# Image loads of the gate stage: by part over all 128 partitions, whole chunks, no half chunks on TensorE

## The chip, the cores and the metric

The kernel runs on the 8 NeuronCores of one Trainium2 chip, one image of the batch on each core. The metric is the device time in microseconds of the slowest core. The time before the change is the median of three runs, 1661.17 us.

## What is computed

The reference has two layers. The first one gates: it convolves the image (512 channels, 128 x 128) with a grouped 3 x 3 filter of stride 2, two input channels to one output channel, clusters the 256 output channels of image 0 (k-means, 10 iterations), averages each image's output over the clusters, fits a mixture of two Gaussians to the averages (10 iterations), and makes one gate a cluster from it. The second one upsamples the gated output, adds the image, filters up, bends (leaky ReLU) and filters down. Cut to what this change touches:

```python
x = conv_general_dilated(sx, w_down, window_strides=(2, 2), padding=((1, 1), (1, 1)), feature_group_count=256)
labels = _kmeans_labels(scaled(x[0]))            # clusters of the channels, from image 0 alone
v5 = einsum('bchw,ck->bkhw', x, soh / counts)    # every image's mean over each cluster
mu, var = _gmm_fit(v5)                           # then a sigmoid gate for each cluster
pre_up = gate[:, :, None, None] * x + x
```

## The kernel before, in words

There are two blocks that run one after the other. `clusters_and_means` (the gate stage) does the convolution, the k-means and the cluster means. `mixture_and_resample` does the mixture, the gate and the whole second layer; nothing of it is changed.

Every core needs the convolution of two images in the gate stage: image 0 (`x_first`), on which the clusters rest, and its own (`x_own`). Each is 512 x 128 x 128 floats, 32 MiB. An image is taken in 8 chunks (`CHUNKS`) of 16 input rows, which give 8 output rows (`CROWS`), so there are 16 chunks (`ALL`), numbered `t` or `k`. A chunk goes into one of three buffers, `rows[b]`, of shape 128 partitions x 4 parts (`PARTS`) x 17 row slots (`SLOTS`) x 128. Input channel a*256 + c*64 + p is held in partition a*64 + p (`ROW_TILE` is 64), part c. Slot 0 is the last input row of the chunk before, copied by POOL (`copy_edge`, L291 to L297); slots 1 to 16 are the chunk's own rows.

The loads are issued by SP (`load_half`, L257 to L264): for each chunk two halves h of 8 rows, and for each half two DMAs, one for a = 0 (partitions 0 to 63) and one for a = 1 (partitions 64 to 127), each with all four parts: 64 partitions x 4 parts x 4 KB = 1 MB. A half has its own semaphore (`loaded[b][h]`). The loop on SP (L271 to L277) waits, from chunk 3 on, for the convolution of chunk t-3 (`conv_mm`) ahead of half 0, and for the edge row of chunk t-2 (`edge_copied`) ahead of half 1. Behind chunk 0 it issues the filter loads; behind all chunks the loads of `wc_all` and, as each quarter of the own image is ready, the stores of `own_px` to `conv_dram` (L283 to L287).

TensorE convolves a chunk in 9 groups g (the taps), each of 8 matmuls: 4 parts x 2 halves of the partitions, 64 rows of the array by 32 columns, 512 output elements each (`conv_group`, L334 to L358). The program names 72 matmuls a chunk; in the records each is two passes, 144. Group 0 waits for the load of the chunk, group 6 for its edge row. Chunks 0 and 15 are done by halves (`conv_by_halves`, L364): all 9 groups on output rows 0 to 3, then all 9 on rows 4 to 7, so that the work on the first half waits for the first half alone. Its moving operand is 256 wide.

For image 0, TensorE goes on with the transposes (L374) and the Gram matrix (L385) of the chunk before. Then comes the k-means (L426 to L439), a chain between DVE and TensorE, into which the groups of chunks 8 to 11 are laid (`own_groups`). Chunks 12 to 14 follow, between the statistics of the clusters and the cluster means (`means_of`), then chunk 15, the last means, and the block ends. ScalarE takes each convolved chunk out of PSUM, DVE takes minima and maxima.

Of the kernel before, what the change touches and what calls it, by code (L numbers as in the profile page):

```python
# [31 lines left out]
CROWS = 8  # L32
CHUNKS = HO // CROWS
CHUNK_PX = CROWS * WO
SLOTS = 2 * CROWS + 1
PARTS = 4
PART_OUT, ROW_TILE = P // PARTS, 64
GROUPS = 9
ROW_BUFS = 3
# [54 lines left out]
def build(nc, x_first, x_own, w_down, w_conv, w_up, bias, up_filter, down_filter, consts, out):  # L94
    at = constants()[1]
    ctx = ExitStack()
    with ctx:
# [33 lines left out]
        ALL = 2 * CHUNKS  # L131

        def clusters_and_means(soh, data, own_px):

            with ExitStack() as own:
                def sb(name, shape, dt=F32):
                    return own.enter_context(nc.sbuf_tensor(name, shape, dt))

                def sem(name):
                    return own.enter_context(nc.semaphore(name))  # L140

                xx = sb("xx", [P, CB, PX])
                rows = [sb(f"rows{i}", [P, PARTS, SLOTS, W]) for i in range(ROW_BUFS)]
# [54 lines left out]
                small_loaded = sem("small_loaded")  # L198
                wc_loaded = sem("wc_loaded")
                filter_step = sem("filter_step")  # L200
                loaded = [[sem(f"loaded{b}_{h}") for h in range(2)] for b in range(ROW_BUFS)]
                weights_ready = sem("weights_ready")
                conv_mm = sem("conv_mm")
                shift_ready = sem("shift_ready")
# [41 lines left out]
                def edges(t):  # L246

                    return t - t // CHUNKS
# [5 lines left out]

                @block.sync
                def _(sp):
                    def load_half(t, h):  # L257

                        k, b = t % CHUNKS, t % ROW_BUFS
                        src = (x_first, x_own)[t // CHUNKS].rearrange("(a c p) h w -> a p c h w", a=2, c=PARTS)  # L260
                        lo = 1 + CROWS * h
                        for a in range(2):
                            sp.dma_start(rows[b][ROW_TILE * a:ROW_TILE * (a + 1), :, lo:lo + CROWS, :],
                                         src[a, :, :, 2 * CROWS * k + lo - 1:2 * CROWS * k + lo - 1 + CROWS, :]).then_inc(loaded[b][h], 16)  # L264

                    with nc.allow_non_contiguous_dma(reason="a few small weights"):
                        for a in range(2):
                            sp.dma_start(taps_in[ROW_TILE * a:ROW_TILE * (a + 1)],
                                         w_down.rearrange("(a c m) i h w -> a (m i) c (h w)", a=2, c=PARTS)[a]).then_inc(consts_loaded, 16)
                    sp.dma_start(cst[:], consts[:, 0:n_small]).then_inc(consts_loaded, 16)  # L270
                    for t in range(ALL):  # L271
                        if t >= ROW_BUFS:
                            sp.wait_ge(conv_mm, t - ROW_BUFS + 1)
                        load_half(t, 0)
                        if t >= ROW_BUFS:
                            sp.wait_ge(edge_copied, edges(t - ROW_BUFS + 1))
                        load_half(t, 1)  # L277
                        if t == 0:
                            sp.dma_start(up_f[:], up_filter.rearrange("(o t) -> o t", o=1).to_broadcast([P, FT])).then_inc(small_loaded, 16)
                            sp.dma_start(down_f[:], down_filter.rearrange("(o t) -> o t", o=1).to_broadcast([P, FT])).then_inc(small_loaded, 16)  # L280
                            sp.dma_start(filter_at[:].rearrange("p k o -> p (k o)"), consts[:, n_small:n_small + 2 * UH]).then_inc(small_loaded, 16)
                    sp.dma_start(wc_all[:].rearrange("p k n -> p (k n)"), w_conv.rearrange("k n -> (k n)").rearrange("(o t) -> o t", o=1).to_broadcast([P, K * N])).then_inc(wc_loaded, 16)
                    for q in range(NQ):  # L283
                        sp.wait_ge(own_ready, 2 * CB * (q + 1))
                        for cb in range(CB):
                            sp.dma_start(conv_dram[cb * P:(cb + 1) * P, q * QPX:(q + 1) * QPX],
                                         own_px[:, cb, q * QPX:(q + 1) * QPX]).then_inc(conv_stored, 16)  # L287

                @block.gpsimd
                def _(pool):  # L290
                    def copy_edge(t):  # L291

                        b = (t - 1) % ROW_BUFS
                        pool.wait_ge(loaded[b][1], 16 * 2 * ((t - 1) // ROW_BUFS + 1))
                        if t >= ROW_BUFS:
                            pool.wait_ge(conv_mm, t - ROW_BUFS + 1)
                        nc.gpsimd.tensor_copy(rows[t % ROW_BUFS][:, :, 0, :], rows[b][:, :, SLOTS - 1, :]).then_inc(edge_copied, 1)  # L297

                    def filter_done(k, t):

                        return 1 + k * (2 * FT - 1) + 2 * t + 1

                    def add_tap(k, t):
                        acc = (up_t[:], down_t[:].rearrange("p j o -> p (j o)"))[k]
                        if t >= 3 or k and t:
                            pool.wait_ge(filter_step, filter_done(k, t - 2) if t >= 2 else filter_done(0, FT - 1))
                        nc.gpsimd.tensor_scalar(one_tap[t % 2][:] if t else acc, filter_at[:, k, :], float(t), (up_f, down_f)[k][:, t:t + 1],
                                                ALU.is_equal, ALU.mult).then_inc(filter_step, 1)
                        if t:
                            pool.wait_ge(filter_step, filter_done(k, t) - 1)  # L310
                            nc.gpsimd.tensor_tensor(acc, acc, one_tap[t % 2][:], ALU.add).then_inc(filter_step, 1)

                    for t in range(1, ALL):
                        if t % CHUNKS:
                            copy_edge(t)
                        if t == 1:
                            pool.wait_ge(small_loaded, 16 * 3)
                            nc.gpsimd.tensor_scalar(up_f[:], up_f[:], 2.0, None, ALU.mult).then_inc(filter_step, 1)
                            pool.wait_ge(filter_step, 1)
                        if t <= 6:  # L320
                            for i in range(4 * (t - 1), 4 * t):
                                add_tap(*divmod(i, FT))
                        if t == 6:
                            pool.wait_ge(filter_step, filter_done(1, FT - 1))
                            nc.gpsimd.tensor_copy(up_h[:], up_t[:]).then_inc(filter_step, 1)
                            nc.gpsimd.tensor_copy(down_h[:], down_t[:]).then_inc(filter_step, 1)
                            pool.wait_ge(filter_step, filter_done(1, FT - 1) + 2)
                            nc.gpsimd.tensor_tensor(up_l[:], up_t[:], up_h[:].bitcast(F32), ALU.subtract).then_inc(filter_step, 1)
                            nc.gpsimd.tensor_tensor(down_l[:], down_t[:], down_h[:].bitcast(F32), ALU.subtract).then_inc(filter_step, 1)
                    pool.wait_ge(filter_step, filter_done(1, FT - 1) + 4)  # L330

                @block.tensor
                def _(pe):
                    def conv_group(k, g, r_lo=0, r_hi=CROWS):  # L334

                        b, top = k % ROW_BUFS, k % CHUNKS == 0
                        kh, kw = (1, 2, 0)[g // 3], (1, 0, 2)[g % 3]
                        if g == 0:
                            for h in range(r_lo * 2 // CROWS, r_hi * 2 // CROWS):
                                pe.wait_ge(loaded[b][h], 16 * 2 * (k // ROW_BUFS + 1))  # L340
                            if r_lo == 0:
                                if k - 2 >= CHUNKS:
                                    pe.wait_ge(own_ready, 2 * (k - 1 - CHUNKS))
                                elif k >= 2:
                                    pe.wait_ge(xx_ready, 2 * (k - 1))
# [14 lines left out]
                    def conv_chunk(k):  # L360
                        for g in range(GROUPS):
                            conv_group(k, g)

                    def conv_by_halves(k):  # L364
                        for h in range(2):
                            for g in range(GROUPS):
                                conv_group(k, g, h * CROWS // 2, (h + 1) * CROWS // 2)

                    def own_groups(g0, g1):

# [22 lines left out]
                        mm.then_inc(gram_mm, 1)  # L393

                    pe.wait_ge(weights_ready, 1)
                    conv_by_halves(0)
                    for k in range(1, CHUNKS):
                        conv_chunk(k)
                        transposes(k - 1)
# [87 lines left out]
                    turn_means(1)  # L487
                    means_of(4)
                    means_of(5)
                    conv_by_halves(ALL - 1)  # L490
                    turn_means(2)
                    means_of(6)
                    means_of(7)
# [767 lines left out]
```

## Time and profile before

| what | value |
|---|---|
| median of the runs | 1661.17 us (1660.74, 1661.17, 1682.07) |
| the profiled execution, own time | 1661.22 us |
| its span, slowest core (core 7) | 1659.2 us |
| spans of the 8 cores | 1653.1 to 1659.2 us |
| last convolution of the gate stage ends | 332.5 us |
| first matmul of `mixture_and_resample` | 337.18 us |

The span is the time from the first to the last instruction of a core. The engines are PE (TensorE), PEld (its weight loads), DVE, ACT, POOL and SP. In tables by stretch, "DMA share" is the mean busy share of the core's 16 DMA engines, and GB/s what they moved together. "PEclk" is the clock that TensorE was granted: 1.00 is 2.4 GHz and 0.50 is 1.2 GHz.

### The profile page before, as it was taken

To read this page: it belongs to the slowest core of one execution; us is meant where nothing else is said; L and a number is where in the kernel's file an instruction comes from. 1 tells how busy PE (TensorE), PEld (TensorE's weight loads), DVE (VectorE), ACT (ScalarE), POOL (GpSimd) and SP (SyncE) were. 2 spreads that over 40 slices of the span, in tenths; PEclk is the share of its full clock that TensorE was granted. 3 is DMA by queue.
4 is the path that set the end of the run, shared out by engine and by line. 5 is a ranking of instruction groups with operands and counts; after the bars stand their busy time and mean duration, and the time that the engine had idled before them with its cause. 6 is when DMAs were issued, how large, how long until landed. Compare 5 with 4: busy or idle time off the path is not lost.

```text
span 1659.2 us, 32578 instructions; the slowest of 8 cores (1653.1 to 1659.2 us)
## 1 busy us (share of the span) xinstructions
PE 1453.4 (88%) x11835; PEld 1243.1 (75%) x11835; DVE 985.5 (59%) x2059; ACT 823.8 (50%) x1683; POOL 612.3 (37%) x967
## 2 busy tenths in 40 slices
PE   3576796711399999999999999999999999999998
PEld 1233442310399999999999999999999999999998
DVE  1111341068666676666676667666667666766665
ACT  0000001011266666666666666666666666666665
POOL 1332000001244444444444444444444444444441
PEclk9788798855599999999999999999999999999999
DMA  9999999940022222221222222222222222222101
GB/s 186 216 217 219 218 203 218 244 122 0 0 55 55 55 55 61 76 70 55 55 57 66 55 55 55 60 74 73 55 56 56 67 55 55 55 59 74 48 27 39
DMA packets 120621, 145.98 MB, mean 88 GB/s; under 512 B 20624, under 2 KB 86160, under 8 KB 120464
## 3 DMA queue, kind: packets, MB, share of 16 engines
q1 hardware_dynamic: 120464, 143.90, 36.6%
q8 instruction: 96, 1.57, 0.4%
q14 instruction: 61, 0.50, 0.1%
HBM read 106.14 MB, written 37.75 MB: 87 GB/s over the span
## 4 chain that ended last, share of the span: by engine, by line
PE 73%; issue 3%; DVE 3%; ACT 0%; POOL 0%; DVEq 0%; POOLq 0%
PE bank L983 28%; PE twin L961 11%; PE bank L993 11%; PE bank L971 11%; PE twin L971 11%; PE bank L931 2%; DVE prod L1137 0%; DVE maha L1124 0%; DVE sums L1141 0%; DVE wdiff L1120 0%; ACT sq L1020 0%; DVE diff L1111 0%; PE bank L948 0%; POOL lift L904 0%; DVE top L1135 0%
## 5 line engine op out<-in xcount | busy, mean ns | idle before, releaser
L983 PE MATMUL bank<-down_t,leaky 128*128 128x128 f32 x4096 | 498.3, 275 | 0.2 <-DVE leaky L1199 0.2
L983 PEld LDWEIGHTS bank<-down_t,leaky 128*128 128x128 f32 x4096 | 479.1, 191 | 0.6 <-issue 0.3
L911 POOL TENSOR_TENSOR x_l<-x_sum,x_h 128x256 fp32r<-128x256 f32 x256 | 187.4, 732 | 683.5 <-ACT x_h L1041 683.5
L1199 DVE SCALAR_TENSOR_TENSOR leaky<-twin,slope_t 128x512 f32<-128x512 f32 x256 | 177.1, 692 | 309.7 <-ACT slope_t L1054 309.7
L1047 ACT ACTIVATE dn_h<-bank 128x512 fp32r<-128x512 f32 x256 | 153.4, 599 | 304.5 <-PE bank L983 304.5
L1206 DVE TENSOR_TENSOR up_l<-twin,up_h 128x512 fp32r<-128x512 f32 x256 | 177.0, 691 | 64.9 <-ACT up_h L1035 35.2
L1190 DVE SCALAR_TENSOR_TENSOR x_sum<-lift,coef,img 128x128 f32<-128x128 f32 x512 | 190.6, 412 | 0.0
L1035 ACT ACTIVATE up_h<-twin 128x512 fp32r<-128x512 f32 x256 | 153.2, 599 | 61.2 <-PE twin L961 57.9
L1199 DVE SCALAR_TENSOR_TENSOR leaky<-bank,slope_t 128x512 f32<-128x512 f32 x256 | 177.2, 692 | 0.6 <-ACT slope_t L1054 0.6
L1212 DVE TENSOR_TENSOR dn_l<-bank,dn_h 128x512 fp32r<-128x512 f32 x256 | 174.3, 681 | 1.6 <-ACT dn_h L1047 1.6
L1054 ACT ACTIVATE slope_t<-bank 128x512 f32<-128x512 f32 x256 | 153.4, 599 | 28.2 <-PE bank L971 0.7
L1054 ACT ACTIVATE slope_t<-twin 128x512 f32<-128x512 f32 x256 | 152.9, 597 | 26.4 <-PE twin L971 2.7
L961 PE MATMUL twin<-up_h,x_h 128*128 128x256 f32 x512 | 157.3, 307 | 2.7 <-POOL x_l L911 2.7
L993 PE MATMUL bank<-dn_h,down_h 128*128 128x256 f32 x512 | 145.2, 284 | 0.7 <-DVE dn_l L1212 0.7
L993 PE MATMUL bank<-dn_l,down_h 128*128 128x256 f32 x512 | 144.9, 283 | 0.0
L961 PE MATMUL twin<-up_h,x_l 128*128 128x256 f32 x512 | 144.6, 282 | 0.0
L961 PE MATMUL twin<-up_l,x_h 128*128 128x256 f32 x512 | 144.5, 282 | 0.0
L993 PE MATMUL bank<-dn_h,down_l 128*128 128x256 f32 x512 | 143.5, 280 | 0.0
L885 POOL TENSOR_TENSOR img<-img,bias_all 128x512 f32<-128x512 f32 x128 | 132.9, 1038 | 12.6 <-DMA img<-in_x_own 12.6
L353 PE MATMUL twin<-rows,conv_wts 64*32 64x512 f32 (+7 forms) x1296 | 86.2, 673 | 51.8 <-issue 29.7
L971 PE MATMUL twin<-up_h 128*128 128x512 f32 x256 | 122.2, 477 | 1.4 <-DVE up_l L1206 1.4
L353 PE MATMUL bank<-rows,conv_wts 64*32 64x512 f32 (+3 forms) x1296 | 84.0, 656 | 42.5 <-issue 25.0
(218 smaller groups left out, 2366.9 us busy)
## 6 DMA issues: line engine op xcount, KB each, us to landing
rows<-in_x_first SPq DMA_DIRECT2D x32, 1024.0 KB, 35.1
rows<-in_x_own SPq DMA_DIRECT2D x32, 1024.0 KB, 34.1
out<-res SPq DMA_DIRECT2D x64, 512.0 KB, 3.6
conv_dram<-own_px SPq DMA_DIRECT2D x8, 512.0 KB, 21.0
low<-conv_dram SPq DMA_DIRECT2D x32, 128.0 KB, 4.0
img<-in_x_own SPq DMA_DIRECT2D x32, 0.5 KB, 7.6
cst<-in_consts SPq DMA_DIRECT2D x1, 447.0 KB, 5.6
filter_at<-in_consts SPq DMA_DIRECT2D x1, 256.0 KB, 22.5
```

Of the source, the lines that this page charges most:

```text
L353: mm = pe.matmul(acc[PART_OUT * c:PART_OUT * (c + 1), r0:r_hi, w0:], conv_wts[ROW_TILE * a:ROW_TILE * (a + 1), c, 3 * kh + kw, :], rows[b] ...
L911: nc.gpsimd.tensor_tensor(x_l[u % 3][:], x_sum[u % 3][:], x_h[u % 3][:].bitcast(F32), ALU.subtract).then_inc(x_low, 1)
L961: mm = pe.matmul(u1_acc[:, i * UH:(i + 1) * UH], part[u % 3][:, i, :], filt[:], start=(n == 0), stop=(n == 2))
L971: mm = pe.matmul(u2_acc[k][:], filt[:, k * P:(k + 1) * P], part[u % 2][:], start=(n == 0), stop=(n == 2))
L983: mm = pe.matmul(d1_acc[u % 2][:, at:at + W], leaky[u % 2][k][:, i, j * P:(j + 1) * P], down_t[:, k, :], start=(k == j == i == 0), stop=(k ...
L993: mm = pe.matmul(d2_acc, filt[:, j, :], part[u % 3][:, j, :], start=(j == n == 0), stop=(j == 1 and n == 2))
L1047: nc.scalar.activation(dn1_h[u % 3][:].rearrange("p j w -> p (j w)"), d1_acc[u % 2][:], ACT.Copy).then_inc(d1_high, 1)
L1054: nc.scalar.activation(slope_t[k][:], u2_acc[k][:], ACT.Copy, scale=SLOPE * GAIN).then_inc(slope_out, 1)
L1190: ins = v.scalar_tensor_tensor(out=x_sum[u % 3][:, i, :], in0=lift[q % 2][:, n, :], scalar=coef[:, c:c + 1], in1=img[q % IMGS][:, 2 * n + ...
L1199: v.scalar_tensor_tensor(out=leaky[u % 2][k][:].rearrange("p i h -> p (i h)"), in0=u2_acc[k][:], scalar=GAIN, in1=slope_t[k][:], op0=ALU.m ...
L1206: v.tensor_tensor(up1_l[u % 2][:], u1_acc[:], up1_h[u % 2][:].bitcast(F32), ALU.subtract).then_inc(u1_low, 1)
L1212: v.tensor_tensor(dn1_l[u % 3][:].rearrange("p j w -> p (j w)"), d1_acc[u % 2][:], dn1_h[u % 3][:].bitcast(F32).rearrange("p j w -> p (j w ...
```

## The change

A chunk is loaded by four DMAs, one for each part c, where there were four by half h and partition half a. Each takes all 16 rows of the chunk, 8 KB in a row of memory, to all 128 partitions: 128 x 8 KB = 1 MB. The pattern of the source is `src[c]` of the view `c a p h w`: 2 values of a, 64 of p, and 2048 contiguous floats. That of the destination is 128 partitions of 2048 contiguous floats. Both waits of SP stand ahead of the chunk's first DMA. There is one semaphore a buffer, and it is complete at 64 more. `copy_edge` and group 0 of the convolution wait for the whole chunk. Chunks 0 and 15 are convolved as the others are, and `conv_by_halves` is gone.

```diff
-                loaded = [[sem(f"loaded{b}_{h}") for h in range(2)] for b in range(ROW_BUFS)]
+                loaded = [sem(f"loaded{b}") for b in range(ROW_BUFS)]
...
-                    def load_half(t, h):
+                    def load(t):
 
                         k, b = t % CHUNKS, t % ROW_BUFS
-                        src = (x_first, x_own)[t // CHUNKS].rearrange("(a c p) h w -> a p c h w", a=2, c=PARTS)
-                        lo = 1 + CROWS * h
-                        for a in range(2):
-                            sp.dma_start(rows[b][ROW_TILE * a:ROW_TILE * (a + 1), :, lo:lo + CROWS, :],
-                                         src[a, :, :, 2 * CROWS * k + lo - 1:2 * CROWS * k + lo - 1 + CROWS, :]).then_inc(loaded[b][h], 16)
+                        src = (x_first, x_own)[t // CHUNKS].rearrange("(a c p) h w -> c a p h w", a=2, c=PARTS)
+                        for c in range(PARTS):
+                            sp.dma_start(rows[b][:, c, 1:SLOTS, :],
+                                         src[c, :, :, 2 * CROWS * k:2 * CROWS * (k + 1), :]).then_inc(loaded[b], 16)
...
                     for t in range(ALL):
                         if t >= ROW_BUFS:
                             sp.wait_ge(conv_mm, t - ROW_BUFS + 1)
-                        load_half(t, 0)
-                        if t >= ROW_BUFS:
                             sp.wait_ge(edge_copied, edges(t - ROW_BUFS + 1))
-                        load_half(t, 1)
+                        load(t)
...
-                        pool.wait_ge(loaded[b][1], 16 * 2 * ((t - 1) // ROW_BUFS + 1))
+                        pool.wait_ge(loaded[b], 16 * PARTS * ((t - 1) // ROW_BUFS + 1))
...
                         if g == 0:
-                            for h in range(r_lo * 2 // CROWS, r_hi * 2 // CROWS):
-                                pe.wait_ge(loaded[b][h], 16 * 2 * (k // ROW_BUFS + 1))
+                            if r_lo == 0:
+                                pe.wait_ge(loaded[b], 16 * PARTS * (k // ROW_BUFS + 1))
...
-                    def conv_by_halves(k):
-                        for h in range(2):
-                            for g in range(GROUPS):
-                                conv_group(k, g, h * CROWS // 2, (h + 1) * CROWS // 2)
-
...
-                    conv_by_halves(0)
+                    conv_chunk(0)
...
-                    conv_by_halves(ALL - 1)
+                    conv_chunk(ALL - 1)
```

## Rows read from the trace of the kernel before

**Rows 1.** The page, part 2: busy tenths in 40 slices of the span

```profile
PE   3576796711399999999999999999999999999998
...
DMA  9999999940022222221222222222222222222101
GB/s 186 216 217 219 218 203 218 244 122 0 0 55 55 55 55 61 76 70 55 55 57 66 55 55 55 60 74 73 55 56 56 67 55 55 55 59 74 48 27 39
```

**Rows 2.** Windows of 40 us of the gate stage: busy time, clock, DMA

```profile
core 7: us, PE busy (x) PEld busy (x) DVE busy (x) ACT busy (x) POOL busy (x), PEclk, DMA share, GB/s
...
60.00:100.00 40.00, 26.21 (x328) 10.51 (x320) 6.12 (x10) 3.87 (x10) 15.48 (x17) 0.79 1.04 216
...
180.00:220.00 40.00, 31.00 (x252) 22.05 (x250) 20.99 (x103) 2.68 (x8) 1.23 (x2) 0.79 1.04 219
220.00:260.00 40.00, 39.32 (x544) 16.85 (x540) 18.84 (x121) 4.00 (x8) 1.23 (x2) 1.00 0.98 201
260.00:300.00 40.00, 26.97 (x356) 9.29 (x348) 2.81 (x15) 5.86 (x13) 1.23 (x2) 0.83 1.04 218
```

**Rows 3.** The page, part 6: DMA issues, KB each, us to landing

```profile
rows<-in_x_first SPq DMA_DIRECT2D x32, 1024.0 KB, 35.1
rows<-in_x_own SPq DMA_DIRECT2D x32, 1024.0 KB, 34.1
```

**Rows 4.** Timeline of PE: convolutions of image 0 and idle before

```profile
50.87 10.17 PE L353 MATMUL bank<-rows,conv_wts 64*32 64x512 f32 x144 [15.14 <-DMA rows<-in_x_first]
...
70.22 10.71 PE L353 MATMUL twin<-rows,conv_wts 64*32 64x512 f32 x144 [8.16 <-issue]
80.86 1.09 PE L382 MATMUL bank<-cst,xx 128*128 128x128 f32 x8
81.79 2.78 PE L391 MATMUL bank<-xs_t 128*128 128x256 f32 x16
90.19 10.93 PE L353 MATMUL bank<-rows,conv_wts 64*32 64x512 f32 x144 [5.63 <-issue]
```

**Rows 5.** Short windows: cst and first image loads; stores; loads of 512 B rows

```profile
4.00:6.00 2.00, 0.00 (x0) 0.00 (x0) 0.00 (x0) 0.00 (x0) 0.00 (x0) 1.00 0.96 215
...
324.00:326.00 2.00, 1.11 (x16) 0.40 (x17) 0.00 (x0) 0.00 (x0) 0.00 (x0) 0.61 1.06 389
...
325.00:330.00 5.00, 4.29 (x88) 2.41 (x80) 0.00 (x0) 0.00 (x0) 0.00 (x0) 0.50 0.99 374
...
352.00:354.00 2.00, 0.00 (x0) 0.00 (x0) 1.75 (x7) 0.83 (x3) 0.00 (x0) 0.50 1.05 290
```

**Rows 6.** DMA view of 322 to 334 us: GB/s in 40 slices of 0.3 us

```profile
GB/s 185 278 287 330 370 389 384 464 382 382 382 382 287 382 300 328 410 396 410 410 382 437 396 382 355 369 410 246 191 164 150 150 96 41 55 55 0 0 0 55
```

**Rows 7.** Timeline of PE: chunk 15 by halves, and the end of the stage

```profile
318.00 4.36 PE L353 MATMUL bank<-rows,conv_wts 64*32 64x256 f32 x144
324.73 1.11 PE L353 MATMUL bank<-rows,conv_wts 64*32 64x256 f32 x16 [2.37 <-DMA rows<-in_x_own]
326.55 6.02 PE L353 MATMUL bank<-rows,conv_wts 64*32 64x252 f32 x128 [0.71 <-issue]
332.50 0.44 PE L479 MATMUL bank<-cst,gram 128*128 128x128 f32 x2
...
337.18 0.38 PE L936 MATMUL bank<-cst,soh 128*8 128x128 f32 x2 [1.37 <-PEq L135]
```

**Rows 8.** Timeline of PE: last chunk of image 0, k-means, chunk 13

```profile
168.33 11.15 PE L353 MATMUL bank<-rows,conv_wts 64*32 64x512 f32 x144 [4.99 <-issue]
...
193.00 0.33 PE L414 MATMUL bank<-cst,gram 128*128 128x128 f32 x1 [2.22 <-DVE gram L638]
...
229.17 2.04 PE L353 MATMUL bank<-rows,conv_wts 64*32 64x512 f32 x32
...
259.06 3.64 PE L446 MATMUL bank<-xx,ohn_pad 128*32 128x512 f32 x32
...
286.42 11.17 PE L353 MATMUL bank<-rows,conv_wts 64*32 64x512 f32 x144 [7.94 <-issue]
```

**Rows 9.** Timeline of SP: its DMA issues

```profile
2.81 3.57 SPq L263 DMA_DIRECT2D rows<-in_x_first  x4
...
298.96 37.81 SPq L286 DMA_DIRECT2D conv_dram<-own_px  x8
```

## The prediction

> **What bounds the kernel now.** I read the page's slices first. The reader is to see two stages: up to about 330 us the DMA row is at 9 while PE wavers between 3 and 9; from about 400 us PE is at 9 and DMA at 2 [rows 1]. The change touches only the first of these. In it, the windows of 40 us say who is full: the DMA share is 1.04 at 216 to 219 GB/s, while TensorE works 26 to 31 of 40 us; only within the k-means, at 220 to 260 us, is it full as well (39.32 of 40) [rows 2]. The list of issues has 32 + 32 loads of 1024 KB, each 34 to 35 us from issue to landing [rows 3]. 64 x 1.0486 MB is 67.1 MB, and at 218 GB/s that is 308 us of the stage's 337, or 4.8 us a load; so some seven loads are always queued. Chunks reach TensorE every 19 to 20 us (50.87, 70.22, 90.19), it needs some 10.5 us for a convolution and 3.7 for transposes and Gram matrix, and it stands idle in between, 5.6 to 15 us at a time [rows 4]. So the gate stage is bound by the image loads, and the number that decides this change is their rate.
>
> What sets 218 GB/s? It isn't the 16 DMA engines' own limit: at the same full share they move 389 GB/s at 324 to 326 us and 374 over 325 to 330 us, when the stores of `own_px` from all 128 partitions are queued behind the last loads (these stores were issued from 298.96 us on) [rows 5, 9]. Reads from memory to all 128 partitions, in rows of only 512 B (the images of the second block), run at 290 GB/s [rows 5]. The loads of 64 partitions at a time are what is slow. That speaks for the half of the partitions as the narrow place, and it is what this change would widen, if all else stayed as it is.
>
> **The change, part by part.**
>
> *The number of transfers* is the same, 4 of 1 MB a chunk, 64 in all; SP issues as many as before and the bytes are the same. The runs in memory become 8 KB in place of 4 KB. I cost that at nothing: fewer, longer rows can only help a little, and the estimate of the rate below is from rows of 4 KB.
>
> *How a transfer is divided over the 16 engines* is the part that decides. Every transfer of the kernel before has, on both sides, an outermost count of 64 or 128 (partitions, or channels, or image rows), and in those stretches all 16 engines are full [rows 2, 5]. The new source has an outermost count of 2: the channels of part c are two blocks of 64, 256 channels apart, which can't be merged into 128; the destination has 128. If a transfer is cut along the outermost count of both sides, it falls in two pieces, each with its 64 rows of 8 KB, and two engines carry it while 14 stand idle. Since all four transfers of a chunk, and all 64, are cut the same way, they would all sit on the same two engines. No row of this trace shows a transfer with an outermost count below 64, so the cost has to be bounded from both sides: 16 engines (and then a gain, the first rival) or two. I take two, as the count of 2 is there in the pattern and nothing in the change splits it further.
>
> The Trainium skill states just this, in "DMA: Bandwidth & Descriptors", section "Why a DMA increments its semaphore by 16 and not by 1": the number of engines is the largest one up to 16 that divides the sizes of both patterns' slowest dimension that is not 1, and the engines are the lowest-numbered. By that rule k is 2 here; no row of this case shows it yet.
>
> *The rate of one engine* then prices it. Bounds from rows: 290/16 = 18.1 GB/s (rows of 512 B, where each short row costs) [rows 5]; 374/16 = 23.4 over 5 us of 4 KB rows [rows 5]; the slices of 0.3 us reach 410/16 = 25.6, 437/16 = 27.3 and once 464/16 = 29.0 [rows 6]. The 218/16 = 13.6 of the image loads [rows 2] is left out as a bound: there 16 engines share what the 64 partitions take in, here one engine would have each half of the partitions for itself. All of these rows are of 16 engines together, which also share the memory; two alone should come near the upper ones. I take 26.3 GB/s, between 25.6 and 27.3, so 52.6 GB/s for two.
>
> Sum of the loads: each engine carries half of 67.1 MB, 33.55 MB / 26.3 GB/s = 1276 us, or 80 us a chunk. The first image bytes flow at about 5 us [rows 5], behind `cst`, and the small loads between add some 2 us on the two engines. The last chunk lands at about 5 + 2 + 1276 = 1283 us. Are the engines ever without work? A chunk's buffer is free one convolution (10 to 15 us) after it has landed, and by then two further chunks, 160 us of work, are queued. So they aren't, in the k-means either, whose rounds would wait for chunks 8 to 11 and go on within 15 us of each.
>
> *Both waits ahead of the first DMA of a chunk, and one semaphore*: SP waits for the edge of chunk t-2 as well before it issues anything of chunk t. The edge copy follows the landing of chunk t-3 and is done before that chunk's convolution is. Nothing; hidden by the two queued chunks, in either case of the engine count.
>
> *No half chunks.* Chunk 0 starts when it has all landed, but in a stage bound by its loads that is hidden; at the end it isn't. Before, the second half of chunk 15 began at 324.73, when its load had landed, ended at 332.5, and the next block's first matmul came at 337.18: 12.5 us from landing to the end of the stage [rows 7]. Now a whole chunk of 144 passes follows the last landing. From idle such a chunk took 10.17 to 10.93 us [rows 4], then the same 4.7 us follow: 15.4 us, 3 us more. Bounds: 9.2 us (144 passes at 2.04 us for 32 [rows 8]) to some 16.4 us for a chunk at half the clock.
>
> *The small transfers behind.* The stores of `own_px` are queued behind the last load on the two engines, a sixteenth of each: some 0.2 MB, 8 us; `conv_dram` is read only for the first `lin`, which stands in the fifth round of the mixture, tens of us later. Hidden.
>
> *The second block* is untouched, 1659.2 - 337.2 = 1322 us.
>
> Sum: 1283 + 15.4 + 1322 = 2620.4 us of span, against 1659.2 of the profiled execution, 961 us more. Around the span lie 2.0 us (1661.22 - 1659.2), and the profiled time is that of the median, 1661.17. Forecast: 2622 us.
>
> **The rivals.**
>
> *All 16 engines carry the new loads, and the narrow place is widened: faster.* For it: 374 to 389 GB/s from 128 partitions and 290 with short rows [rows 5]. Against it: the outermost 2. The loads of a chunk would take 11 to 14.5 us, less than TensorE's work of 13.1 (9.2 + 1.1 + 2.8 [rows 4, 8]) or near it, so TensorE becomes the bound. First chunk landed at 19 us, convolved by 29.5; six more at 13.1 us, 108; the last one and the way to the k-means as before, 193.0 - 168.33 = 24.7, less 2 for the clock: 131. K-means with chunks 8 to 11 to 262.7 as before, 69.7: 200. Chunk 12 with the statistics 11; chunks 13 to 15 9.2 each; means and transposes between them 4; tail 4.7: 248 against 337.2, 89 us less. Time 1572 us.
> The Trainium skill has that too, in "SBUF — State Buffer", section "Door 1: The DMA port swizzle (why `[64,N]` ≈ `[32,N]`)": 64 partitions reach 8 of 16 ports, about 218 GB/s, and 128 reach all. The trace agrees as to the 218. By that rule alone the time would be the 1572 us of this rival.
>
> *Faster loads don't come, but nothing breaks*: 16 engines are used and the rate stays at 218, because the reads and not the destination hold it. Then only the lost half chunks count, 3 to 8 us after the last landing: 1667 us. Against it, the 290 GB/s of the reads with short rows.
>
> *Two engines, but slow ones*: each row of 8 KB is fetched with its latency in sight. At 18.1 GB/s an engine, 1854 us of loads and 3200 us in all; at 23.4, 1434 us and 2780.
>
> **How the numbers follow.** Two engines: 0.83, of which 0.03 slower than 2950 us. Sixteen and wide: 0.14. Sixteen at the old rate: 0.03. The predicted time is that of the likeliest, 2622 us. The range is that case's own: from 29.0 GB/s an engine (1157 us of loads, 2503 us; with 10 us for a shorter tail and start, 2490) to 2950 us, which is 20.9 GB/s, between the 23.4 and the 18.1. The other cases, 0.17, and the slow end, 0.03, are left out. A measurement of this kernel can tell about 2% from no change; faster by more than that 0.14, within it 0.03, slower 0.83.
>
> **What would show it right or wrong.** Right: the windows of the gate stage show a DMA share near 2/16 = 0.125 at some 52 GB/s for about 1280 us; TensorE starts a convolution every 80 us; a load of 1 MB, with as many queued as before, takes some 140 us from issue to landing (seven at 20 us); the first matmul of the second block comes at about 1300 us, and what follows takes 1322 us as before. Wrong in its main step: a share near 1 at over 218 GB/s and convolutions every 13 to 15 us, with TensorE busy almost throughout up to 250 us. Wrong in size: a share of 0.125 at a rate well off 52 GB/s.

## The result and the profile after

The kernel with the change takes 2619.88 us (median of four runs, 2609.4 to 2651.35), against 1660.95 us for the kernel before. The ratio is 1.571, 95% interval 1.553 to 1.589. In some executions of these kernels two cores or more show a lower granted clock and take longer (cores 0 and 1 in two of these four, 2629.38 and 2651.35 us; the other two took 2609.4 and 2610.37 us), and where a range of executions is given below, such ones are left out. The profiled execution took 2609.4 us; its slowest core, core 3, has a span of 2607.4 us, 948 us more than the 1659.2 us of before. The forecast was 2622 us. How the 948 us came about is read from the same views as before. First, the page's part 2, busy tenths in 40 slices of the span, here 65 us each.

```profile
PE   0112012221322221011206999999999999999999
...
DMA  1111111111111111111401122212221221222121
GB/s 55 56 53 54 53 53 54 53 54 54 53 54 54 54 54 53 54 54 53 141 10 27 49 64 62 70 44 70 62 62 51 70 62 51 63 62 69 44 54 33
```

Where [rows 1] had a 9 for 330 us, DMA is at 1 for 19 slices, some 1240 us. No resource looks full: TensorE is at 0 to 3, DMA at 1. Only the line of GB/s, flat at 53 to 56, says that something is at its limit. From slice 22 on the picture is the old one. The windows (columns as in [rows 2]) give the share in hundredths:

```profile
100.00:500.00 400.00, 68.92 (x824) 29.38 (x824) 17.54 (x29) 10.06 (x27) 42.04 (x48) 0.58 0.13 53
```

In [rows 2] the share is 1.04, at four times the bytes in a second. A share of 0.13 can be 2 engines all the time or 16 engines an eighth of it. The trace's records of single packets settle that: between 100 and 1200 us two packets are in flight for 96% of the time and three for the other 4% (in the kernel before, from 60 to 300 us, 16 or more are for 97%). Each carries 8 KB in 0.31 us, as a count over 12 us also gives (the queue of the loads from 800 to 812 us: packets, MB, share of 16 engines):

```profile
q1 hardware_dynamic: 78, 0.64, 12.6%
```

12.6% of 16 x 12 us, divided by 78 packets, is 0.31 us, or 26.4 GB/s. The semaphores of the loads say two as well: they are updated 3 times for each load, once as its issue ends and twice as its two parts land, where the kernel before has 16 updates a load. The timeline of PE has the chunks:

```profile
86.81 10.40 PE L350 MATMUL twin<-rows,conv_wts 64*32 64x512 f32 x144 [86.81 <-DMA rows<-in_x_first]
166.29 10.26 PE L350 MATMUL bank<-rows,conv_wts 64*32 64x512 f32 x144 [69.08 <-DMA rows<-in_x_first]
...
245.14 10.18 PE L350 MATMUL twin<-rows,conv_wts 64*32 64x512 f32 x144 [67.57 <-DMA rows<-in_x_first]
...
1270.75 11.02 PE L350 MATMUL bank<-rows,conv_wts 64*32 64x512 f32 x144 [66.15 <-DMA rows<-in_x_own]
...
1285.72 0.38 PE L928 MATMUL bank<-cst,soh 128*8 128x128 f32 x2 [0.73 <-PEq L135]
```

From the first chunk to the last are 1183.9 us for 15 chunks, 78.9 us each (19 to 20 in [rows 4]). That is 4.19 MB (a chunk) / 78.9 us = 53.1 GB/s, or 26.6 GB/s for each of two engines. TensorE's own work hasn't changed: a convolution takes 10 to 11 us, as in [rows 4], and then it waits 65 to 69 us for a load. From the last landing to the second block are 15.0 us (12.5 in [rows 7]); behind it, 2607.4 - 1285.7 = 1321.7 us, as before. The view of the tile `rows` has the issues of the loads (shortest, median and longest, in ns, with the first and last start):

```profile
L262 SPq DMA_DIRECT2D rows<-in_x_first x32: 559/19363/35914, 2.8 to 576.3; - x32
L262 SPq DMA_DIRECT2D rows<-in_x_own x32: 5261/19362/36467, 595.7 to 1207.6; - x32
```

SP is held 19.4 us in an issue, about the time of one load (1.0486 MB / 53.1 GB/s = 19.7 us), so it issues at the pace of the two engines. By the updates of the semaphores a load lands 63 us after its issue began and 43 us after it ended (medians of 64), and when SP begins an issue, three earlier loads haven't landed yet (59 of 64 times).

### The profile page after: what moved, and what is told of

Its sections match the earlier page's. It is cut to its first block, busy times and chain, and to the rows that moved or that the text cites. A ratio compares the mean times of both kernels' runs of the same rounds, so it can differ in the third digit from the quotient of the medians.

```text
span 2607.4 us, 32014 instructions; the slowest of 8 cores (2603.6 to 2607.4 us)
## 1 busy us (share of the span) xinstructions
PE 1464.1 (56%) x11547; PEld 1236.9 (47%) x11547; DVE 984.3 (38%) x2059; ACT 823.2 (32%) x1683; POOL 611.4 (23%) x967
## 4 chain that ended last, share of the span: by engine, by line
PE 47%; issue 2%; DVE 2%; ACT 0%; POOL 0%; DVEq 0%; POOLq 0%
PE bank L975 18%; PE twin L953 7%; PE bank L985 7%; PE bank L963 7%; PE twin L963 7%; PE bank L923 1%; DVE prod L1129 0%; DVE maha L1116 0%; DVE sums L1133 0%; DVE wdiff L1112 0%; ACT sq L1012 0%; DVE diff L1103 0%; PE bank L940 0%; POOL lift L896 0%; DVE top L1127 0%
## 5 line engine op out<-in xcount | busy, mean ns | idle before, releaser
L350 PE MATMUL bank<-rows,conv_wts 64*32 64x512 f32 (+1 forms) x1152 | 85.7, 741 | 521.6 <-DMA rows<-in_x_first 261.9
L350 PE MATMUL twin<-rows,conv_wts 64*32 64x512 f32 (+3 forms) x1152 | 88.2, 756 | 512.3 <-DMA rows<-in_x_first 283.4
L350 PEld LDWEIGHTS bank<-rows,conv_wts 64*32 64x32 f32 x1152 | 21.7, 124 | 571.8 <-DMA rows<-in_x_first 263.3
L350 PEld LDWEIGHTS twin<-rows,conv_wts 64*32 64x32 f32 x1152 | 22.5, 126 | 560.8 <-DMA rows<-in_x_own 230.4
L294 POOL COPY rows<-rows 128x512 f32<-128x512 f32 x14 | 8.6, 612 | 1133.7 <-DMA rows<-in_x_own 627.1
L582 DVE TENSOR_REDUCE mn_q<-xx 128x1 f32<-128x512 f32 x16 | 10.9, 681 | 533.6 <-ACT xx L494 533.6
```

The costliest lines, as they stand in the source:

```text
L350: mm = pe.matmul(acc[PART_OUT * c:PART_OUT * (c + 1), r0:r_hi, w0:], conv_wts[ROW_TILE * a:ROW_TILE * (a + 1), c, 3 * kh + kw, :], rows[b] ...
```

## The experiments

**One number changed: the outermost count of the source.** Three kernels differ from the changed one in `a=2` alone; they convolve other channels than the reference does.

```diff
-                        src = ....rearrange("(a c p) h w -> c a p h w", a=2, c=PARTS)
+                        src = ....rearrange("(a c p) h w -> c a p h w", a=4, c=PARTS)     # count4; 8: count8; 16: count16
```

> As the changed kernel, but the source's view has an outermost count of 4 (32 channels each) in place of 2; destination, bytes, row length and number of loads are the same. It loads other channels into a partition, so the convolution is over other channels than the reference's. Theory (the outermost count of the source says how many DMA engines carry a load, each at 26.6 GB/s): 4 engines, 106 GB/s, a chunk every 39.4 us, DMA share 0.25, loads done at about 638 us, time about 1978 us. Rival (loads of 8 KB rows to all 128 partitions are slow in themselves, or one queue's loads are): the count does nothing, a chunk every 78.8 us and about 2610 us.

> The same with an outermost count of 8 (16 channels each), again other channels in a partition than the reference's. Theory: 8 engines, 213 GB/s, a chunk every 19.7 us, share 0.5, time about 1662 us, like the kernel before. Rival of slow loads: 2610 us. Rival in between (engines share something from some count on): a rate below 213 GB/s.

> The same with an outermost count of 16 (8 channels each), again other channels in a partition than the reference's. Theory: all 16 engines and all 128 partitions, over 290 GB/s, chunks ready before TensorE needs them, so TensorE's work of 13.1 us a chunk sets the pace in image 0; time about 1572 us. Rival (memory gives a core no more than 218 GB/s of reads while all 8 load): 1662 to 1667 us.

Windows of the kernel with 4, then with 8, then with 16:

```profile
100.00:500.00 400.00, 156.57 (x1767) 75.03 (x1743) 56.10 (x241) 17.94 (x44) 39.25 (x47) 0.67 0.26 106
```

```profile
10.00:40.00 30.00, 0.00 (x0) 0.00 (x0) 0.00 (x0) 0.00 (x0) 0.02 (x1) 1.00 0.53 140
70.00:150.00 80.00, 54.61 (x680) 23.22 (x672) 12.25 (x20) 7.74 (x20) 32.90 (x37) 0.82 0.51 214
```

```profile
100.00:160.00 60.00, 42.01 (x514) 19.70 (x520) 9.64 (x16) 5.81 (x15) 19.09 (x23) 0.88 1.01 233
```

The share goes 0.13, 0.26, 0.51, 1.01: twice the count, twice the engines. The updates of the semaphores go with it: 3, 5, 9 and 16 a load, that is one for each engine and, below 16, one as the issue ends. The rate goes 53, 106, 214, which is 26.5 to 26.8 GB/s an engine, so up to 8 engines nothing else holds the loads once they are under way (the start is slower, see below). Destination, bytes, row length, queue and number of loads are the same in all four, so the rival (such loads are slow in themselves) falls. This settles the main step: the count decides.

The times: 1986.65 us with 4 (one run, 1978 expected; chunk 0 came at 53.5 us where 46.4 were reckoned, and the rest fits), 1707.5 us with 8 (one run, 1662 expected) and 1645.54 us with 16 (1572 expected), a ratio of 0.9915 to before, interval 0.9899 to 0.9932. Two of the three thus missed. With 8, the first 40 us ran at 140 GB/s with the same 8 engines full (a packet took some 0.5 us and not 0.31), so chunk 0 came at 40.1 us in place of 25, and the chunks came at the expected pace only later. On the slowest core the second block starts at 363.0 us where 338 were reckoned. The other 20 us lie behind the loads: the unchanged second block takes 1342.4 us on that core at a granted clock of 0.94, and 1321.5 us on core 4 at 0.97. The cause of the slow start was not tried; a possible one stands further down.

With 16 engines and all 128 partitions the rate is 233 GB/s, 14.6 an engine, hardly more than the 218 of before. So my first rival (16 engines and 128 partitions, hence wide) was incomplete in its conditions: these two don't suffice.

**Each load cut in two, one for each half of the partitions.** Source and destination both lead with 64.

```diff
-                            sp.dma_start(rows[b][:, c, 1:SLOTS, :],
-                                         src[c, :, :, 2 * CROWS * k:2 * CROWS * (k + 1), :]).then_inc(loaded[b], 16)
+                            for a in range(2):
+                                sp.dma_start(rows[b][ROW_TILE * a:ROW_TILE * (a + 1), c, 1:SLOTS, :],
+                                             src[c, a, :, 2 * CROWS * k:2 * CROWS * (k + 1), :]).then_inc(loaded[b], 16)
```

> As the changed kernel, with each load of 1 MB cut in two of 512 KB, one for each half of the partitions, so that the outermost count is 64 on both sides; rows of 8 KB, whole chunks and one semaphore a buffer stay (complete at 128 more). Theory: 16 engines again, but each load reaches 64 partitions alone, so 218 GB/s, a chunk every 19.3 us, share about 1; time about 1664 us (the kernel before plus 3 us for the missing half chunks). Rival (8 KB rows are slow): 2610 us. If the half of the partitions is not what holds the loads of before: well over 218 GB/s.

```profile
60.00:120.00 60.00, 41.88 (x504) 19.24 (x504) 10.35 (x17) 5.81 (x15) 23.68 (x26) 0.86 1.02 227
```

All 16 engines and 227 GB/s: the whole loss is gone by this cut alone, and with it some of the old time, 1644.16 us, in one run. 8 KB rows aren't slow. The 20 us under the expected 1664 come from the rate: chunk 0's convolution starts at 26.10 us and chunk 15's at 305.86, 18.7 us a chunk and not 19.3, and the load of chunk 15 has landed 19 us earlier than in [rows 7]. It is one run, and whether it is the longer rows or the shorter turns between the halves was not tried apart.

**The order of the channels, so that 128 rows lead.** Part c takes 128 consecutive channels. The convolution's output channels then lie in another order in the partitions, and four places follow it.

```diff
-                        src = ....rearrange("(a c p) h w -> c a p h w", a=2, c=PARTS)
+                        src = ....rearrange("(c p) h w -> c p h w", c=PARTS)
...
-                                         w_down.rearrange("(a c m) i h w -> a (m i) c (h w)", a=2, c=PARTS)[a])
+                                         w_down.rearrange("(c a m) i h w -> a (m i) c (h w)", a=2, c=PARTS)[a])
...
-    (p[:, None, None] + P * np.arange(CB)[None, :, None] == picks)
+    (p[:, None, None] // PART_OUT * 2 * PART_OUT + PART_OUT * np.arange(CB)[None, :, None] + p[:, None, None] % PART_OUT == picks)
...
-   sp.dma_start(low[q % 2][0:HO], lows[:, IN_LOWS * q:IN_LOWS * (q + 1), :])
+   c, a, j = IN_LOWS * q // (2 * PART_OUT), IN_LOWS * q // PART_OUT % 2, IN_LOWS * q % PART_OUT
+   at = P * a + PART_OUT * c + j
+   sp.dma_start(low[q % 2][0:HO], lows[:, at:at + IN_LOWS, :])
...
-   v.tensor_copy(soh_t[:], bank[5][0:K, 0:C])
+   v.tensor_copy(soh_t[:].rearrange("k (c a j) -> k c a j", c=PARTS, a=2),
+                 bank[5][0:K, 0:C].rearrange("k (a c j) -> k c a j", a=2, c=PARTS))
```

> The change as it seems meant: part c holds 128 consecutive channels (channel c*128 + a*64 + p in partition a*64 + p), so each load of 1 MB has 128 rows on both sides; the order of the 256 output channels in the partitions changes, and the first points, the read of conv_dram and the order of the cluster table follow it. All of the computation is there. Theory: 16 engines, over 290 GB/s, TensorE bound, time about 1572 us. Rival: reads are held at 218 GB/s, 1662 to 1667 us.

Its windows and its timeline of PE:

```profile
60.00:120.00 60.00, 54.95 (x754) 29.30 (x744) 15.32 (x25) 9.68 (x25) 26.42 (x31) 1.00 0.99 328
```

```profile
77.01 8.45 PE L350 MATMUL twin<-rows,conv_wts 64*32 64x512 f32 x144 [0.45 <-DMA rows<-in_x_first]
...
90.39 8.37 PE L350 MATMUL bank<-rows,conv_wts 64*32 64x512 f32 x144 [1.29 <-DMA rows<-in_x_first]
...
252.91 0.38 PE L930 MATMUL bank<-cst,soh 128*8 128x128 f32 x2 [0.73 <-PEq L135]
```

328 GB/s, a chunk every 13 us, TensorE busy 55 of 60 us at its full clock, and the second block 84 us earlier than in [rows 7]. 1577.07 us, ratio 0.9453 (0.9327 to 0.9579). It was expected at 1572: here the rival's reckoning holds.

**Why 16 blocks give 233 and 128 rows give 328.** Both reach all partitions with all engines. They differ in how far apart in memory the engines read, and in how the transfer is divided. Two more kernels, in short form (they, too, convolve other channels than the reference does):

```diff
+   stride4:      x.rearrange("(p c) h w -> c p h w", c=PARTS), then src[c, :, ...]
+   count16near:  x.rearrange("(e g s p) h w -> e s g p h w", e=2, g=16, s=2), then src[c // 2, c % 2, :, :, ...]
```

> As the changed kernel, but part c holds channels c, c+4, c+8 and so on, so that the source has an outermost count of 128, one channel every 256 KB; it convolves other channels than the reference. Question: with a count of 16 in place of 128 the loads ran at 230 GB/s and not at the 328 of the loads by channel. Theory A (it is where the engines read: with the count of 16 they stand 2 MB apart in memory, by channel 512 KB, and here, 8 channels of 256 KB to an engine, 2 MB again): about 230 GB/s, a chunk every 18 to 18.5 us, about 1645 us. Theory B (it is how the transfer is divided, over 16 blocks in place of 128 rows): over 300 GB/s, about 1577 us.

> As count16, with the 16 blocks of 8 channels 1 MB apart in place of 2 MB, again not the reference's channels. Theory A (distance in memory): faster than 230 GB/s, so under 1645 us. Theory B (the division over 16 blocks): 230 GB/s and 1645 us as before.

The windows of the first and of the second:

```profile
60.00:100.00 40.00, 38.06 (x517) 20.85 (x515) 11.23 (x19) 6.04 (x16) 25.81 (x30) 1.00 0.99 337
```

```profile
60.00:120.00 60.00, 44.44 (x551) 19.84 (x536) 11.56 (x19) 7.73 (x20) 23.74 (x27) 0.86 1.02 232
```

With 128 leading and rows four times as far apart as by channel (256 KB and not 64, so that eight of them span the 2 MB of the slow one): 337 GB/s and 1571.01 us. With 16 leading and half the distance between the blocks (1 MB and not 2): 232 GB/s and 1646.09 us. The theory of the distance falls on both sides (one run each, 75 us apart), and the division is left. The packets of 8 KB show it too: with 16 blocks each takes 0.57 us, nearly as in `apart` (0.58), whose loads reach 64 partitions, against 0.31 with 2, 4 or 8 engines under way and 0.38 to 0.40 with 128 rows leading.

What the division does inside is argued, not shown. The Trainium skill ("DMA: Bandwidth & Descriptors", section "The descriptor swizzle") has each engine of a 128-partition transfer write partitions of one port alone. If 16 blocks put eight neighbouring partitions on an engine instead, these lie on two ports by its map, and engines in step would use half of the ports at a time. No row here shows which partitions an engine wrote.

The slow starts point the same way, though this too is argued. By the same map engines in step would be on four ports with a count of 8, on two with 4, and each on a port of its own with 2. If a port takes in what one engine moves alone, 26.6 GB/s, that is an estimate of 106, 53 and 53 GB/s (and 213 for 16 blocks, where 232 was measured, so they can't be in step all the time). The kernel with 8 blocks started at 140 GB/s and went to 214, the one with 4 started at 64 to 85 and went to 107, and the one with 2, where two engines have two ports, had no slow start. The kernel with 4, from 0 us on in slices of 7.5 us:

```profile
GB/s 70 64 85 108 128 104 104 104 109 106 106 108 105 108 108 105 107 107 108 108 105 106 108 107 108 108 106 107 106 107 107 106 106 108 107 106 108 106 108 107
```

Why 4 or 8 engines would fall out of step after a while and 16 not is open.

**Half chunks and the form of the loads.** First the kernel before with whole chunks on TensorE and its loads untouched:

```diff
-                    conv_by_halves(0)
+                    conv_chunk(0)
...
-                    conv_by_halves(ALL - 1)
+                    conv_chunk(ALL - 1)
```

> The kernel before with its loads as they are, but chunks 0 and 15 convolved whole: the part of the change that concerns TensorE alone. Theory: chunk 0 starts at 28.6 us in place of 18.4, hidden by the loads; at the end 15.4 us in place of 12.5 follow the last landing, so 3 us more, 1664 us, within 3 to 8 us of before. Rival: the start counts too (10 us), 1671 us or more.

The median is 1663.02 us, the ratio 0.9996 (0.9950 to 1.0042); that interval is wider than the 3 us in question. The executions tell more: nine took 1662.14 to 1664.37 us and nine of the kernel before 1658.31 to 1661.54, without overlap and 2.8 us apart by their medians (1662.87 and 1660.08). In the profile, on core 7 (the core of the rows of before):

```profile
322.80 10.24 PE L353 MATMUL bank<-rows,conv_wts 64*32 64x512 f32 x144 [5.70 <-issue]
...
337.00 0.38 PE L936 MATMUL bank<-cst,soh 128*8 128x128 f32 x2 [0.74 <-PEq L135]
```

The tail is 14.2 us and not 12.5. On this core the last chunk started 1.9 us earlier than the second half in [rows 7], which hides it: the second block begins at 337.00 against 337.18. On cores 4, 5 and 6 of the same two executions it begins at 336.1, 338.1 and 337.6 against 331.5, 335.7 and 332.2. So the missing half chunks cost about the 3 us reckoned. The rival, that the start counts too (1671 us or more), falls.

Then the order by channel with other loads. `by_channel_halves` has half chunks and a load of 2 MB (4 parts by 8 rows) for each, `halves_1mb` two of 1 MB (2 parts), `rows_4k` has the same 1 MB loads with whole chunks, and `one_load` has whole chunks in one load of 4 MB, 8 KB rows (in short form):

```diff
+   by_channel_halves:  for h in range(2): sp.dma_start(rows[b][:, :, lo:lo + CROWS, :], src[:, :, lo_row:lo_row + CROWS, :])
+   halves_1mb:         for h in range(2): for c in (0, 2): sp.dma_start(rows[b][:, c:c + 2, lo:lo + CROWS, :], ...)
+   rows_4k:            the same loads as halves_1mb, one semaphore a buffer, conv_chunk for all chunks
+   one_load:           sp.dma_start(rows[b][:, :, 1:SLOTS, :], src[:, :, 2 * CROWS * k:2 * CROWS * (k + 1), :])
```

> The same order of channels with the half chunks of the kernel before: one load of 2 MB (128 partitions, 4 parts, 4 KB rows) for each half chunk, chunks 0 and 15 convolved by halves. Theory: chunk 0's first half starts some 5 us earlier and at the end TensorE is the bound and not the load, where halves cost two passes of 256 columns in place of one of 512; so 0 to 5 us under the kernel with whole chunks, about 1569 us. Rival: 4 KB rows are slower than 8 KB rows from 128 partitions, and it is over 1580.

> The kernel with loads by channel, one load of 4 MB (128 partitions, 4 parts, rows of 8 KB) for each whole chunk in place of four of 1 MB. The version with half chunks, 2 MB loads and 4 KB rows was 30 us slower than the one with whole chunks. Theory A (the size of a load: engines run apart within a large one, and its semaphore waits for the last): slower than 1577, some 1600 us. Theory B (the row of 4 KB or the half chunks): about 1577 us.

> The kernel with loads by channel and half chunks, each half chunk loaded by two loads of 1 MB (2 parts each) in place of one of 2 MB; rows stay 4 KB. Theory A (size of a load): about 1577 us. Theory B (rows of 4 KB): about 1606 us.

> The kernel with loads by channel and whole chunks, four loads of 1 MB a chunk as there, but each of 2 parts by 8 rows (rows of 4 KB in memory and in the buffer) in place of 1 part by 16 rows (8 KB). Against the version with half chunks and 1 MB loads (1589 us) only the half chunks are gone, against the one with whole chunks (1577) only the length of the rows differs. Theory A (the length of the rows costs): about 1589 us. Theory B (the half chunks cost: their waits and their passes of 256 columns): about 1577 us.

| kernel (all by channel) | load | rows | chunks 0, 15 | us | ratio to before |
|---|---|---|---|---|---|
| by_channel | 4 x 1 MB | 8 KB | whole | 1577.07 | 0.9453 (0.9327 to 0.9579) |
| one_load | 1 x 4 MB | 8 KB | whole | 1573.51 | 0.9433 (0.9316 to 0.9549) |
| rows_4k | 4 x 1 MB | 4 KB | whole | 1590.73 | 0.9580 (0.9559 to 0.9600) |
| halves_1mb | 4 x 1 MB | 4 KB | halves | 1589.36 | 0.9531 (0.9440 to 0.9622) |
| by_channel_halves | 2 x 2 MB | 4 KB | halves | 1606.60 | 0.9635 (0.9553 to 0.9717) |

By the medians, half chunks do nothing (1589 against 1591), rows of 4 KB in place of 8 cost 13 us, and with 4 KB rows a load of 2 MB costs 17 more than two of 1 MB. My theory of the size alone falls with `one_load`, the largest load and the fastest kernel; that the size matters with short rows is left, and why is open. The intervals of neighbours overlap. The executions themselves fall in three groups: 1572.0 to 1578.0 us with rows of 8 KB (`by_channel` and `one_load`), 1587.5 to 1592.6 with 4 KB and loads of 1 MB, 1602.3 to 1610.2 with 4 KB and loads of 2 MB; within a group no order is firm. The cost of the short rows is seen early in the stage, in the windows of 8 to 90 us of `by_channel` and of `rows_4k`:

```profile
8.00:90.00 82.00, 58.90 (x800) 25.89 (x800) 16.30 (x27) 10.47 (x25) 39.43 (x44) 0.96 0.97 314
```

```profile
8.00:90.00 82.00, 51.06 (x696) 21.43 (x704) 13.24 (x22) 8.53 (x20) 34.59 (x39) 0.92 0.99 299
```

Nearly the same share moves 5% less (`halves_1mb`, with the same rows, moved 309 GB/s in this window, 2% less), and TensorE gets 104 passes fewer done. Of the versions that do all of the work, one load of a whole chunk by channel is the fastest here, by the medians 86.7 us under the kernel before; its executions (1572.0 to 1574.4) touch those of `by_channel` (1574.3 to 1578.0).

## Why the prediction came out as it did

**The engines.** "Two engines carry it while 14 stand idle" was the step on which all hung, and no row of before could carry it. The two packets in flight and the two landings of each load show it, and the counts 4, 8 and 16 show that it is the count of the source. The Trainium skill's rule on the number of engines ("DMA: Bandwidth & Descriptors", section "Why a DMA increments its semaphore by 16 and not by 1") fits all four: the share and the updates give 2, 4, 8 and 16 engines.

**The rate of an engine.** Taken as 26.3 GB/s from slices of 0.3 us of 16 engines; measured 26.6, and the same with 4 and 8 engines once under way. The bounds from longer windows (23.4, 18.1) were too low: they come from 16 engines together, which get less each, as in the 328 GB/s of `by_channel` (20.5 an engine).

**The sum.** Last landing 1270.8 against 1283, a tail of 15.0 against 15.4, a second block of 1321.7 against 1322: span 2607.4 against 2620.4. The 13 us are the rate: 67.1 MB at 53.1 in place of 52.6 GB/s. The terms are thus 13 us too long. That the median of four lies only 2 us from the forecast is luck: the sum was for the profiled execution, and the median is 10 us above that.

**The waits of SP and the buffers** cost nothing, as said: the share doesn't fall below 0.13 from 100 to 1240 us. The reason was partly wrong. "160 us of work" was to be queued when a chunk lands; in fact three loads are under way, some 60 us of work, because SP is held in its issues. That was enough.

**No half chunks.** Priced at 3 us at the end. In the changed kernel the tail is 2.5 us longer than before (15.0 against 12.5), and `whole`, where nothing else is changed, takes 2.8 us more. The term held.

**What would show it.** One sign missed: a load was to take some 140 us from issue to landing, with seven queued. It takes 63 us, of which 19 are the issue itself, with three queued. The page's list of issues has no landing time for these loads; it comes from the updates of their semaphores. The other signs came as said: a share of 0.13 at 53 GB/s, a convolution every 78.9 us, the second block at 1285.7 us and 1321.7 us for it.

**The first rival** was right as to its time (1572 against 1577.07 with 128 rows leading) and incomplete as to when it comes. 16 engines and 128 partitions at count 16 give 1645.54. The prediction had no case between 218 GB/s and wide.

## What to carry to other kernels

Before a load is reshaped to reach more partitions, look at the outermost count of its patterns (the source's is the one varied here): where it was 2, two engines worked, and no resource on the page looked full. The sign is a DMA share that is flat at an eighth (2 engines), a quarter (4) or a half (8) while an engine waits for loads. Cutting each load into two halves of 64 partitions took the whole loss away (1644.16 us). An order of the data in which 128 rows lead on both sides gained more: here it was a matter of renaming channels, and was worth 84 us instead of costing 948.

## What the runs showed of the hardware that was not expected

- All 16 engines at a full share move 232 to 233 GB/s or 328 to 337 GB/s with the same bytes, row length and partitions, by how the transfer is divided: 16 blocks of 8 rows, or 128 rows. Distance in memory (1 or 2 MB between the blocks, 64 or 256 KB between the rows) changed nothing that could be seen beside that.
- One engine moves 26.6 GB/s of 8 KB rows from memory, a row in 0.31 us, with 2, 4 or 8 at work on each of 8 cores once under way.
- A load on 2, 4 or 8 engines updates its semaphore 3, 5 or 9 times, one on 16 engines 16 times. So the number of engines of a load can be counted in the trace.
- The issuing engine was held 19.4 us in the issue of a load for two engines, 9.5 us for four and 4.6 us for eight (medians), with three, four and six earlier loads not yet landed; for 16 blocks an issue took 0.6 us.
- With 8 engines the first 40 us ran at 140 GB/s with the share at 0.53, then at 214 with 0.51: the share is time that packets take, not bytes, and it hides this.
- Rows of 4 KB in place of 8 KB cost 2 to 5% of the rate over 8 to 90 us (309 and 299 against 314 GB/s), and some 13 us of the time.
